# One level of Strassen's scheme in the dense layer of a two-block FFN kernel, with 8-bit sums of Q

**Profiler page.** One profiled execution on the slowest core, in us unless ns is written; L12 is line 12 of the kernel. 1 busy time (PEld: TensorE's weight loads), 2 busy tenths in 40 slices (PEclk: granted clock), 3 DMA queues, 4 the chain that ended last, 5 costly groups with the idle time before them and its releaser, 6 DMA issues. The chain is left out here.

```text
span 2162.3 us, 35720 instructions
## 1 busy us (share of the span) xinstructions
PE 2057.1 (95%) x10608; PEld 1603.1 (74%) x10609; DVE 1234.3 (57%) x1750; ACT 1146.8 (53%) x1579; POOL 665.1 (31%) x684
## 2 busy tenths in 40 slices
PE   4679999999999999999999899999999999999997
PEld 1246666778877788878887578888888888888885
DVE  3546565888888888888887643333333333333333
ACT  0145555888888888888887642222222222222221
POOL 4015444465546555465553210000000000000001
PEclk8789999999999999999999999999999999999998
DMA  6965555565457455655544764444545555444444
GB/s 235 303 202 192 187 189 186 155 188 153 137 161 207 151 154 156 179 168 153 157 138 160 247 214 140 139 139 135 154 146 150 150 150 149 143 145 144 133 134 146
DMA packets 205423, 360.67 MB, mean 167 GB/s; under 512 B 21953, under 2 KB 99393, under 8 KB 200898
## 3 DMA queue, kind: packets, MB, share of 16 engines
q1 hardware_dynamic: 82720, 162.70, 26.5%
q0 software_dynamic: 44544, 152.87, 21.3%
q10 hardware_dynamic: 78114, 44.55, 6.8%
HBM read 249.93 MB, written 110.10 MB: 167 GB/s over the span
## 5 line engine op out<-in xcount | busy, mean ns | idle before, releaser
L801 PE MATMUL psum<-yh,q_sb 128*128 128x512 f32 x2048 | 799.2, 390 | 2.8 <-issue 2.0
L803 PE MATMUL psum<-yl,q_sb 128*128 128x512 f32 x2048 | 797.3, 389 | 0.0
L1225 DVE TENSOR_TENSOR yl<-yr,yh 128x512 fp32r<-128x512 f32 x256 | 176.0, 693 | 556.3 <-ACT yh L968 556.3
L968 ACT ACTIVATE yh<-yr 128x512 fp32r<-128x512 f32 x256 | 159.4, 629 | 612.9 <-PE psum L803 612.9
L801 PEld LDWEIGHTS psum<-yh,q_sb 128*128 128x128 f32 x2048 | 384.4, 188 | 91.2 <-DVE dense_t L1235 5.3
L803 PEld LDWEIGHTS psum<-yl,q_sb 128*128 128x128 f32 x2048 | 384.5, 188 | 78.7
L674 PE MATMUL psum<-act_h,dwt 128*128 128x512 f32 x1024 | 350.7, 423 | 2.6 <-DVE act_l L1131 2.3
L1131 DVE TENSOR_TENSOR act_l<-act_raw,act_h 128x1024 fp32r<-128x1024 f32 x256 | 318.7, 1245 | 29.4 <-ACT act_raw L872 29.4
L589 POOL DMA_DIRECT2D out<-dense_t x128 | 69.2, 540 | 836.0 <-DVE dense_t L1242 821.9
L870 ACT ACTIVATE act_h<-psum 128x1024 fp32r<-128x1024 f32 x256 | 265.3, 1036 | 21.0 <-PE psum L653 20.8
L872 ACT ACTIVATE act_raw<-psum 128x1024 f32<-128x1024 f32 x256 | 267.5, 1045 | 0.0
(11 more groups left out here) (95 smaller groups left out, 2370.8 us busy)
## 6 DMA issues: line engine op xcount, KB each, us to landing
yr<-y_rows SPq DMA_DIRECT2D x256, 256.0 KB, 3.4
xch<-xT SPq DMA_DIRECT2D x64, 512.0 KB, 4.5
x1r<-x_rows SPq DMA_DIRECT2D x128, 256.0 KB, 3.7
out<-dense_t POOLq DMA_DIRECT2D x128, 256.0 KB, 3.6
y_rows<-y_turned ACTq DMA_DIRECT2D x120, 256.0 KB
gw<-g_parts SPq DMA_DIRECT2D x48, 256.0 KB, 5.2
g_parts<-gpart ACTq DMA_DIRECT2D x24, 256.0 KB, 6.3
draw<-down SPq DMA_DIRECT2D x4, 1024.0 KB, 7.6
```

What stands on the lines that cost most here:

```text
L801: nc.tensor.matmul(psum[:, n, :], q_sb[:, k, col:col + P], yh[:, k % 4, :], start=(k == 0), stop=False)
L803: mm = nc.tensor.matmul(psum[:, n, :], q_sb[:, k, col:col + P], yl[:, k % 4, :], start=False, stop=(k == NK - 1))
L968: nc.scalar.activation(yh[:, k % 4, :], yr[:, k % 4, :], ACT.Copy).then_inc(s_yh, 1)
L1225: v.tensor_tensor(yl[:, k % 4, :], yr[:, k % 4, :], yh[:, k % 4, :].bitcast(F32), ALU.subtract).then_inc(s_ysp, 1)
```

**Old kernel.**

| what | value |
|---|---|
| median of 3 runs | 2162.89 us (2160.75 to 2164.72) |
| span of the profiled execution | 2162.3 us |
| TensorE (PE) busy | 2057.1 us, 95% |
| VectorE (DVE) busy | 1234.3 us, 57% |
| ScalarE (ACT) busy | 1146.8 us, 53% |
| GpSimd (POOL) busy | 665.1 us, 31% |
| product with ones starts | 1202.61 us |
| first dense matmul starts | 1213.68 us |
| last dense matmul starts, ends | 2147.21 us, 2147.60 us |
| granted TensorE clock in the middle of the dense stage | 1.00 |

**Reference program.**

```python
# x: (32, 128, 2048) f32; stage 0 and stage 1: a low-rank product and a per-head FFN give x1;
# a per-batch mixer with two products and a mask gives y from x1
def _L1_ffn_ref(y, qweight, weight_scale, weight_zero_point, bias):
    w = (unpack_6_bit(qweight).astype(jnp.float32) - weight_zero_point) * weight_scale   # (2048, 2048)
    return jnp.einsum('bsk,nk->bsn', y, w) + bias
x1 = x + _L0_ffn_ref(...)
out = x1 + _L1_ffn_ref(_L1_cond_ref(x1, ...), ...)
```

**Patch.** Two token groups form a pair, and with the two halves of the inputs (8 k-blocks each) and the two halves of the outputs they make a 2x2 by 2x2 product of blocks. In place of its 8 block products, 7 are computed for each pair (Strassen's scheme), 4 pairs in all. Each product runs over 8 k-blocks ("slots") and 8 banks, with yh and yl as before: 56 slots for each pair.

- Q is unpacked once to int8 in `qi`, for 7 operands: 4 blocks or sums of blocks that are placed by GpSimd, and sums made by VectorE from these. For each slot ScalarE converts one operand of 128x1024 from int8 to fp32r, in 4 buffers (`qf`).
- In 5 of the 7 products the operand of y is a sum or difference of two loaded blocks, made by VectorE; 12 blocks of y are loaded for each k-block and pair, into 8 buffers, in place of 8.
- After each of the 7 products the 8 banks are read out, by ScalarE (products 0, 1, 3) or VectorE (2, 4, 5, 6, with an addition); VectorE makes two more combinations of 8 tiles. Products 1, 3 and 5 go on adding in the same banks.
- The zero point's term and bias come from ScalarE (`zt`), GpSimd adds them to x1, VectorE applies the scale and adds that. The sums of y go through DRAM in place of the product with ones.
- The unpacking is spread over the first 32 slots. The first gathers are of half rows.

```diff
+SUMS = ((1, 0, 1), (0,), (2, 3, 1), (3,), (0, 3, 0), (1, 3, 0), (0, 2, 0))
+QMADE = {1: (1, 6, 0, 0), 3: (3, 5, 2, 0), 4: (4, 2, 0, 0), 5: (5, 5, 0, 1), 6: (6, 6, 2, 1)}
+ACT_OUT = {0: 0, 1: 1, 3: 2}
+DVE_OUT = {2: 0, 4: 1, 5: 2, 6: 3}
...
-        q_sb = sb(st2, "q_sb", [P, NK, D], F32R)
+        qi = sb(st2, "qi", [P, PRODUCTS, HK, HD], I8)
+        qf = sb(st2, "qf", [P, QF, HD], F32R)
...
+            def load_raws(pr, x, first):
+
+                p, kk = divmod(x, HK)
+                for m, which in enumerate(SUMS[p][:2]):
+                    n = raw_number(x) + m
...
+                    if not (first and n < RAWS):
+                        sp.wait_ge(s_ysp, SLOTS * pr + raw_slot(n - RAWS) + 1)
+                    sp.dma_start(y_raw[n % RAWS],
+                                 y_dram[bass.ds(it, 1), :, k % HQ, :].rearrange("o p t -> (o p) t")).then_inc(s_raw[n % RAWS], 16)
...
+            def place_q(r):
+
+                p, kk = divmod(r, HK)
+                pool.wait_ge(s_qb, r + 1)
+                nc.gpsimd.tensor_copy(qi[:, QPLACE[p], kk, :], qraw[:, r % 3, :]).then_inc(s_qi, 1)
+
+            def add_x1(event):
...
+                nc.gpsimd.tensor_tensor(x1r[:, n % 4, :], x1r[:, n % 4, :], zt[:, n % 2, :], ALU.add).then_inc(s_xz, 1)
...
-            for g in range(NG):
-                pe.wait_ge(s_sd, g + 2)
-                nc.tensor.matmul(psum[:, g, :], ones[:], sdiag[:, g % 2, :, :].rearrange("p b t -> p (b t)"),
-                                 start=True, stop=True).then_inc(s_sm, 1)
...
+            def dense_pair(pr):
+                for p in range(PRODUCTS):
+                    for kk in range(HK):
+                        x = HK * p + kk
+                        pe.wait_ge(s_qf, SLOTS * pr + x + 1)
+                        pe.wait_ge(s_ysp, SLOTS * pr + x + 1)
+                        for n in range(NB):
+                            if kk == 0:
+                                q, of = (p - 1, pr) if p else (PRODUCTS - 1, pr - 1)
+                                if q in ACT_OUT:
+                                    wait(pe, s_eva, NB * (3 * of + ACT_OUT[q]) + n + 1)
                                 else:
-                                    pe.wait_ge(s_t, g * NK + half * 8 + n - 7)
...
+                                    wait(pe, s_evd, NB * (4 * of + DVE_OUT[q]) + n + 1)
+                            first_mm = kk == 0 and p in (0, 2, 4, 6)
+                            nc.tensor.matmul(psum[:, n, :], qf[:, x % QF, n * P:(n + 1) * P],
+                                             yh[:, x % 4, :], start=first_mm, stop=False, skip_group_check=True)
+                            mm = nc.tensor.matmul(psum[:, n, :], qf[:, x % QF, n * P:(n + 1) * P], yl[:, x % 4, :],
+                                                  start=False, stop=kk == HK - 1, skip_group_check=True)
...
+            def act_pair(pr, lo, hi, first=False, last=False):
+                for t in range(lo, hi):
+                    p, kk = divmod(t % SLOTS, HK)
+                    if kk == HK - 1 and p in ACT_OUT and valid(t, first, last):
+                        bank_out(pr, p, first)
+                    if valid(t + 3, first, last):
+                        q_operand(pr, t + 3, first)
+                    if valid(t + 3, first, last):
+                        y_high(pr, t + 3, first)
+                    event = final(pr, t + 1, first, last)
+                    if event:
+                        zero_part(event, first)
...
+            def vector_pair(pr, lo, hi, first=False, last=False):
+                for t in range(lo, hi):
+                    p, kk = divmod(t % SLOTS, HK)
+                    ends = kk == HK - 1 and p in DVE_OUT and valid(t, first, last)
+                    if ends and p < PRODUCTS - 1:
+                        bank_out(pr, p)
+                    if p in (3, 4) and valid(t, first, last):
+                        combine(pr, p, kk)
+                    event = final(pr, t, first, last)
+                    if event:
+                        out_row(pr, t, event)
+                    if ends and p == PRODUCTS - 1:
+                        bank_out(pr - 1, p)
+                    if first and 0 <= t + 4 < 4 * HK:
+                        q_bits(t + 4)
+                    if first and (t + 4) // HK in QMADE:
+                        q_make(t + 4)
+                    if valid(t + 4, first, last) and len(SUMS[(t + 4) % SLOTS // HK]) > 2:
+                        y_sum(pr, t + 4, first)
+                    if valid(t + 3, first, last):
+                        y_low(pr, t + 3)
```

More of the change, by code:

```diff
@@ L54 @@
 CREDIT = 1
+NP = NG // 2
+NB = 8
+HK = NK // 2
+HD = D // 2
+PRODUCTS = 7
+SLOTS = PRODUCTS * HK
+SUMS = ((1, 0, 1), (0,), (2, 3, 1), (3,), (0, 3, 0), (1, 3, 0), (0, 2, 0))
+QROWS = ((1, 1), (1, 0), (0, 0), (0, 1))
+QPLACE = (0, 6, 2, 5)
+QMADE = {1: (1, 6, 0, 0), 3: (3, 5, 2, 0), 4: (4, 2, 0, 0), 5: (5, 5, 0, 1), 6: (6, 6, 2, 1)}
+ACT_OUT = {0: 0, 1: 1, 3: 2}
+DVE_OUT = {2: 0, 4: 1, 5: 2, 6: 3}
+RAWS = 8
+QF = 4
 def earlier(i, k, lag):
@@ L121, in build @@
         nzero = sb(top, "nzero", [P, NK], F32)
-        ones = sb(top, "ones", [P, P], F32)
+        qidx = sb(top, "qidx", [P, 2, NK], I32)
         ytot = sb(top, "ytot", [P, B], F32)
+        yturn = sb(top, "yturn", [P, B], F32)
         st01 = ExitStack()
@@ L284, in build @@
         s_qb = sem("q_bits")
+        s_qi = sem("q_placed")
+        s_qm = sem("q_operand_made")
         s_qf = sem("q_ready")
[L286 to L289, removed]
+        s_yst2 = sem("y_totals_stored")
+        s_sum = sem("y_totals_loaded")
+        s_raw = [sem(f"y_loaded{n}") for n in range(RAWS)]
+        s_tb = sem("y_summed")
         s_yh = sem("y_high")
         s_ysp = sem("y_split")
-        s_yu = sem("y_used")
+        s_yu = sem("slot_used")
@@ L300, in build, with valid @@
         block = top.enter_context(nc.Block())
         SMALL = 16 * 13
[L303 to L312, removed]
+        def valid(x, first, last):
+            return not (first and x < 0) and not (last and x >= 0)
@@ new lines, in final @@
+        def final(pr, x, first, last):
+            if x < 0 and x >= -HK and not first:
+                return 32 * pr - 16 + x + HK, 0, 2 * pr - 2, x + HK
+            if 0 <= x < HK and not first:
+                return 32 * pr - 8 + x, 1, 2 * pr - 1, x
+            if last:
+                return None
+            if 24 <= x < 32:
+                return 32 * pr + x - 24, 1, 2 * pr, x - 24
+            if 32 <= x < 40:
+                return 32 * pr + x - 24, 0, 2 * pr + 1, x - 32
+            if 48 <= x < 56:
+                return 32 * pr + x - 32, 0, 2 * pr, x - 48
+            return None
@@ new lines, in raw_number, with raw_slot, sum_number @@
+        def raw_number(x):
+            p, kk = divmod(x % SLOTS, HK)
+            first_raw = sum(min(len(SUMS[n]), 2) for n in range(p)) * HK
+            return first_raw + kk * min(len(SUMS[p]), 2) - (12 * HK if x < 0 else 0)
+        def raw_slot(n):
+            return next(x for x in range(-SLOTS, SLOTS) if raw_number(x) <= n < raw_number(x) + min(len(SUMS[x % SLOTS // HK]), 2))
+        def sum_number(x):
+            p, kk = divmod(x % SLOTS, HK)
+            return sum(len(SUMS[n]) > 2 for n in range(p)) * HK + kk - (5 * HK if x < 0 else 0)
@@ L314, in store_first_bx, with made_number, wait_slot_used @@
+        def made_number(x):
+            p, kk = divmod(x, HK)
+            return sum(n in QMADE for n in range(p)) * HK + kk
+        def wait_slot_used(eng, pr, x):
+            p, kk = divmod(x % SLOTS, HK)
+            before = x // SLOTS
+            if kk < HK - 1:
+                eng.wait_ge(s_yu, (HK - 1) * PRODUCTS * (pr + before) + (HK - 1) * p + kk + 1)
+            else:
+                eng.wait_ge(s_acc, NB * PRODUCTS * (pr + before) + NB * (p + 1))
         def store_first_bx(eng, g):
@@ L439, in load_x1 @@
+            def load_x1(event):
+                f, half, g, n = event
+                row = g * D + (NB * half + n) * P
                 row = row if isinstance(row, int) else sp.snap(row)
-                if n == 0 and isinstance(g, int):
-                    sp.wait_ge(s_qf, NK)
-                wait(sp, s_o, (2 * g + half - 1) * 8 + n - 3)
+                wait(sp, s_o, f - 3)
                 sp.dma_start(x1r[:, n % 4, :], x1_dram[bass.ds(row, P), :]).then_inc(s_x1l[n % 4], 16)
-            load_half(0, 0)
@@ L447, in _, with load_pair @@
[L447 to L454, removed]
+            def load_pair(pr, first=False):
+                for x in range(SLOTS):
+                    load_raws(pr, x, first)
+                    if first and x == 4:
+                        for n in range(4):
+                            sp.dma_start(tot_dram.rearrange("(b i t) -> i b t", i=4, t=B)[n, :, :],
+                                         yturn[n * B:(n + 1) * B, :]).then_inc(s_yst2, 16)
+                    if first and x == 10:
+                        sp.wait_ge(s_yst2, 64)
```

(172 more changed lines are left out.)

143 lines of the change are left out of this document (67 added, 76 removed).

**Predicted.** The prediction took TensorE to bound the dense stage. From 2163 us it took 116 for fewer matmuls and added 3, giving 2050 us, 8 times in 10 between 2033 and 2088 us.

**After the run.** Run time went down by 2.8%.

The kernel after takes 2102.51 us (median of 4 runs, 2100.84 to 2106.26) against 2161.9 us before: ratio 0.9723, 95% interval 0.9705 to 0.9741, so 59 us less. The profiled execution went from a span of 2162.3 to 2099.1 us.

A forecast was written before the change was run, and what follows sets the result against it.

The forecast's parts named there:

- the main term: Dense stage on TensorE: 3584 matmuls, 512 fewer, at 0.227 us each take 814 us in place of 930, gaining 116 us.
- The step that failed: VectorE's work per pair, priced at earlier durations: about 124 us of the pair's 203 us, so it has room.
- The sum itself: Whole kernel's time: 2163 - 116 + 3 gives 2050 us.
- another few: Passages between products and DMA traffic: may take a few us more, no exact size given.
- The work in the first pair that nothing hides: First pair: GpSimd places 32 operands and VectorE has its bits and sums besides, 5 to 15 us not hidden.
- The 27 seams: Passages between products: reading out 8 banks, some 5.6 us, ends about half a microsecond early, so they should mostly hide.
- The transfers: DMA per pair: 160 of 256 KB, about 206 GB/s; mean fits, slots at 289 GB/s come near the limit.
- The start: Before the dense stage: should cost about 3 us less without the product with ones.
- The end behind the last matmul: Tail of the kernel: stays near 15 us.
- The way to a slower kernel: Slot's yl, sums and operands across GpSimd, VectorE, ScalarE take over 4.15 us, not 3.63: about 2175 us; slower chance 0.06.

**Why the prediction was right and wrong.**

The way and the main term were right. The change computes 7 block products in place of 8 for each of 4 pairs of token groups. The kernel became 59 us faster because TensorE bounds the dense stage and has 512 of 4096 matmuls less, 116 us at the 0.227 us that each still takes: of the 224 slots (the 16 matmuls of one block of inputs), 197 run at 3.63 us.

The size was wrong: 2050 us were forecast with a range up to 2088, and 2102.5 were measured. The step that failed is the one that priced VectorE's new work at the durations of before (about 124 us in a pair of 203 us) and found room, and that set GpSimd's new addition, 128 tiles of x1 with the zero point's term, at nothing. Of the 116 us, 60 come back between the matmuls: TensorE was idle for 37.5 us, and 67 matmuls started 0.43 us after the one ahead, about 13 us, while the granted clock stood at 0.50 near such waits. With that addition left out alone (the output then lacks the zero point's term and the bias) the kernel took 2061.4 us, 41 us less and inside the forecast range. The addition on GpSimd, beside a VectorE that was priced without it, is the main cause of the shortfall.

It acts in two ways, by its presence and by the wait for its result. With an addition of the same size that touches nothing of VectorE's and for which nobody waits the kernel took 2093.2 us, so the presence alone costs 32 of the 41 us, and some 9 us are left for the wait. The split is rough, as in that run more of VectorE's output rows met an addition. With the addition made by VectorE itself, 88 us more work on the busier engine, the kernel took 2079.7 us.

How the presence acts is seen in the trace: a combination of two tiles in SBUF takes 0.68 us alone and 2.20 us when GpSimd adds beside it. Of VectorE's 488 two-tile sums and differences with both tiles in SBUF in the dense stage, 60 are longer by over 0.4 us, 65 us in all. Each of the 60 overlaps an addition (46) or a conversion of unpacked weights (14) on GpSimd, and ends 0.54 to 0.56 us behind it (the 8-bit sums 1.08 us), so that most of its own time comes after it. Another 88 overlap one and are not longer by so much; beside 71 of these it is GpSimd's instruction that is longer. The 340 that overlap none keep their time within 0.02 us. Of the 128 in which one tile is in PSUM, 48 overlap one as well, and none is longer. The Trainium skill, "SBUF — State Buffer", section "Who interferes with whom", states that a VectorE instruction with two SBUF inputs contends with a GpSimd instruction that reads SBUF, and that the port pair which the two engines share is an exclusive lock; the numbers just given agree with it.

Point by point:

- The sum itself took the favourable end of its own terms. It added 3 us to 2163 - 116, while the 5 to 15 us for the first pair, less 3 us at the start, make 2 to 12 us before the "another few" for seams and transfers.
- The work in the first pair that nothing hides was put at 5 to 15 us. Its products 3 and 4 (counted from 0) alone lost 29.4 us. Without GpSimd's addition they lost 10.1. What is left is VectorE's own work and a wait in it: its iteration took 4.90 us with nothing stretched, of which 1.14 us waited for the unpacked operand to be placed, against a slot of 3.63. Neither making the 8-bit sums later in the iteration (2108.0 us) nor placing the operands by ScalarE (2104.1 us) gained anything while the addition was there.
- The 27 seams, the passages from one product to the next, were to hide mostly. 26 us were lost at those after product 4 in the last three pairs and after product 6, the last of a pair. Pricing VectorE's read-out of the 8 banks alone missed what stands ahead of it in VectorE's program: an output row that waits for GpSimd, and GpSimd for an x1 that is asked for late. With x1 loaded two slots earlier and nothing else changed the seams after product 6 went from 19.4 to 8.9 us and the kernel took 2095.5 us; without the addition they were 9.0 us.
- The transfers were named as coming near their limit. That is not what set the larger half of the loss after product 6: the same bytes, asked for earlier, halved it. What sets the rest was not tested.
- The start gained 6.5 us where 3 were forecast; in the six other runs of the new scheme the first dense matmul started from 0.9 us earlier to 3.6 us later, so some of this may be chance. The end behind the last matmul grew by 3.7 us where no growth was forecast; without the addition it grew by 0.5 us.
- The way to a slower kernel, a chain between GpSimd, VectorE and ScalarE of over 4.15 us per slot, had the right place and the wrong extent: such slots, of 4.3 to 10.6 us, exist, but in two products of the first pair, at the seams and at the start, 24 of 224 in all.

What stays open: what the 22 us that remain between the matmuls without the addition come from in each place (10 us in products 3 and 4 of the first pair, 9 us at the seams after product 6, 3 us elsewhere). The earlier loads and the addition on VectorE were not run together.

**What to carry to other kernels.**

Work moved to an idle GpSimd is not free for a VectorE that has only room on the average: price each VectorE instruction with two inputs in SBUF that may meet it at its own duration plus that of GpSimd's instruction (here 0.68 us became 2.20 us), and look for such pairs where VectorE's iteration is near the length of a slot of TensorE, the time that TensorE takes for one step of its loop. Here 88 us of additions on the busier engine were 23 us cheaper than 197 us on the idle one. And where an engine runs its program in order, read what stands ahead of the instruction that TensorE waits for: its wait is inherited, however short the instruction itself is.

**What the runs showed of the hardware.**

GpSimd's addition of 128x512 f32 took 1.26 us at its shortest and 1541 ns in the mean. The 34 that meet no VectorE instruction with two SBUF inputs took 1.26 to 1.31 us; 43 took over 1.55 us, and each of these meets one, so GpSimd is held up by VectorE as well. VectorE did the same addition in 688 ns. The Trainium skill, "GPSIMD Engine Reference", section "4.1 Engine selection", calls GpSimd about twice as slow as VectorE for two-input elementwise work; undisturbed it is 1.9 times here, 1284 against 688 ns, and 2.2 times by the mean of 1541 ns. An addition on GpSimd stretched even VectorE's int8 sum, from 1.23 to 2.29 us, but not the read-out of a PSUM bank with a tile of SBUF, whose mean was 676 to 682 ns with 48 of 128 beside a GpSimd instruction, and 678 to 680 ns without the addition.
